# Entering a selective scan by tiles, with a layer norm and half of a softplus moved into its loop

### Which function is being tuned?

```python
x = silu(causal_conv(x, kern) + conv_b)          # 1024 channels, 512 tokens, 4 batches
x_dbl = einsum('bld,ed->ble', x, x_proj_w)
dt, Bm, Cm = x_dbl[..., :128], x_dbl[..., 128:144], x_dbl[..., 144:]
dt = softplus(einsum('blr,dr->bld', dt, dt_proj_w) + 2 * dt_proj_b)
deltaA = exp(dt[..., None] * -exp(A_log))
deltaB_u = dt[..., None] * Bm[:, :, None, :] * x[..., None]
states = scan(h = deltaA * h + deltaB_u)         # 16 states
y = sum(states * Cm[:, :, None, :], axis=-1) + x * D
x = layernorm(residual + einsum('bld,ed->ble', y * z, out_proj_w))
```

### Which lines change?

- Ahead of the loop, the sums for the step size's input are taken up tile by tile as the convolved tiles come (into PSUM bank 2), those for B and C likewise into bank 3. VectorE does the max(z, 0) of the first four tiles. The last steps of the softplus and the product with x are done for tiles 0 and 1, then 2 and 3.
- The softplus of batch 0's tiles 4 to 7, and the layer norm of the last batch ahead of the scan, move into iterations of batch 0's loop.
- In the loop, the softplus no longer uses VectorE: ScalarE makes 1 - (1 + e), and three DMAs that GpSimd issues (`accum_op=add`, half a batch each) add it to e, add the logarithm to max(z, 0) and add the rest. For first halves ScalarE then copies the sum from `du` to `dt`. That is done for all halves but batch 0's first, seven in all.
- The iterations of the next batch's projection, B, C, loads, output and residual shift by a few.

The diff, cut:

```diff
...
+        MEAN_FIRST, CENTER_FIRST, SQUARE_FIRST, VAR_FIRST = 10, 13, 14, 17
+        ROOT_FIRST, INVERSE_FIRST, SPREAD_FIRST, SCALE_FIRST = 19, 20, 23, 25
...
@@ -747,8 +763,10 @@
 
             def times_b(b, i):
                 k, (j, n) = UN * b + i, unit(i)
-                if i % 32 == 0:
-                    pool.wait_ge(s["du_ok"], 2 * b + i // 32 + 1)
+                if b == 0 and i in (0, NS, 2 * NS):
+                    pool.wait_ge(s["du_ok"], i // NS + 1)
+                elif i % 32 == 0:
+                    pool.wait_ge(s["du_ok"], 2 * b + i // 32 + 2)
                 wait_bc(pool, k)
                 pool.wait_ge(s["red_mm"], k + 1)
                 nc.gpsimd.tensor_tensor(dB[:, k % 4], du[:, j:j + 2],
...
+            def add_linear(b, h):
+                n = chain_of(b, h)
+                wait(pool, "sp_m", n + 1)
+                e = spe.rearrange("p (c t) -> p c t", c=4) if h == 0 else spe
+                nc.gpsimd.dma_start(e, row(du[:, 4:8]) if h else spm, accum_op=ALU.add).then_inc(s["sp_two"], 16)
+
+            def target(b, h):
+                return row(dt[:, b % 2, 4:8]) if h else row(du[:, 0:4])
+
+            def add_log(b, h):
+                wait(pool, "sp_l", chain_of(b, h) + 1)
+                nc.gpsimd.dma_start(target(b, h), spu, accum_op=ALU.add).then_inc(s["sp_two"], 16)
+
+            def add_rest(b, h):
+                n = chain_of(b, h)
+                pool.wait_ge(s["sp_two"], 32 * (n + 1))
+                nc.gpsimd.dma_start(target(b, h), spe, accum_op=ALU.add).then_inc(s["sp_sum"], 16)
...
+                b, p = k // UN, k % UN // 2
+                first = 1 if b else 3
+                if p in (first, first + 1, first + 3):
+                    (add_linear, add_log, None, add_rest)[p - first](b, 1)
+                if b + 1 < B and p in (23, 24, 26):
+                    (add_linear, add_log, None, add_rest)[p - 23](b + 1, 0)
...
+            def dt_first(c):
+                wait(act, "sp_r", c + 1)
+                nc.scalar.activation(spe[:, c * T:(c + 1) * T], psum[:, 4 + c % 2], ACT.Abs, bias=dtb2[:, c:c + 1]).then_inc(s["dt_ok"], 1)
...
+            def one_plus_next(b, h):
+
+                if h and b:
+                    act.wait_ge(s["sp_two"], 32 * (chain_of(b, 0) + 1))
+                ch.link(nc.scalar.activation(spu, spe, ACT.Identity, bias=1.0))
+
+            def minus_linear(b, h):
+
+                if h and b:
+                    act.wait_ge(s["db_ok"], UN * b)
+                to = du[:, 4:8] if h else spm
...
+            def log_next(b, h):
+                wait(act, "sp_m", chain_of(b, h) + 1)
+                nc.scalar.activation(spu, spu, ACT.Ln).then_inc(s["sp_l"], 1)
+
+            def dt_out(b):
+
+                act.wait_ge(s["sp_sum"], 16 * (chain_of(b, 0) + 1))
+                if b >= 2:
+                    act.wait_ge(s["y_mm"], 2 * B + b - 1)
+                nc.scalar.copy(dt[:, b % 2, 0:4], du[:, 0:4]).then_inc(s["dt_cp"], 1)
...
-                if c == 3:
-                    square_act(act, 2 * B - 1)
-                if c == 6:
-                    root_act(act, 2 * B - 1)
-            bc_out(0)
-            xdt_out(0)
-            dt_parts(0, 0)
-            dt_parts(0, 2)
-            exp_half(0, 0)
-            one_plus(0, 0)
-            dt_in(0, 4)
-            dt_in(0, 6)
             act.wait_ge(s["red_mm"], 4)
             skip_term(0, 0)
+            xdt_out(0)
+            for c in range(4):
+                dt_first(c)
+            exp_half(0, 0)
+            bc_out(0)
+            one_plus(0, 0)
             log_half(0, 0)
-            abs_half(0)
-            exp_half(0, 1)
-            one_plus(0, 1)
-            log_half(0, 1)
+            act.wait_ge(s["xd_ok"], 2)
             decay(0, 0, 0)
...
+                    if b == 0:
+                        if p == 0:
+                            dt_in(0, 4)
+                            dt_in(0, 6)
+                        if p == 1:
+                            abs_half(0)
+                        if p == 2:
+                            exp_half(0, 1)
+                            one_plus_next(0, 1)
+                        if p == SQUARE_FIRST:
+                            wait_dt(act, 0, 1)
+                            square_act(act, 2 * B - 1)
+                        if p == ROOT_FIRST:
+                            root_rows_act(act, 2 * B - 1)
+                    if p == (0 if b else 3):
+                        minus_linear(b, 1)
+                    if p == (1 if b else 4):
+                        log_next(b, 1)
+                    if b == B - 1 and p == SQUARE_LAST[0]:
+                        wait_dt(act, b, 1)
...
-                        if p in TAP_AT:
-                            first_tap(nx, TAP_AT.index(p))
+                        if p - 1 in x_at:
+                            first_tap(nx, x_at.index(p - 1))
                         if p == 19:
                             xdt_out(nx)
-                        if p == 20:
+                        if p == 23:
                             bc_out(nx)
-                        if p in (22, 23):
-                            dt_parts(nx, 2 * (p - 22))
-                        if p == 24:
+                        if p in (20, 21):
+                            dt_parts(nx, 2 * (p - 20))
+                        if p == 21:
                             exp_half(nx, 0)
-                        if p == 25:
-                            one_plus(nx, 0)
-                        if p == 26:
-                            log_half(nx, 0)
+                        if p == 22:
+                            one_plus_next(nx, 0)
+                            minus_linear(nx, 0)
+                        if p == 23:
+                            log_next(nx, 0)
                         if p in (27, 28):
                             dt_in(nx, 4 + 2 * (p - 27))
+                        if p == 28:
+                            dt_out(nx)
...
+            def rectify(c):
+                dve.wait_ge(s["dt_mm"], c + 1)
+                v.tensor_scalar(du[:, c], psum[:, 4 + c % 2], dtb2[:, c:c + 1], 0.0, ALU.add, ALU.max).then_inc(s["sp_r"], 1)
+
+            def log1p_rest():
+
+                dve.wait_ge(s["sp_a"], 1)
                 v.scalar_tensor_tensor(out=spe, in0=spu, scalar=-1.0, in1=spe, op0=ALU.add, op1=ALU.subtract).then_inc(s["sp_d"], 1)
...
-            def softplus_log(b, h):
-                dve.wait_ge(s["sp_d"], 2 * b + h + 1)
-                dve.wait_ge(s["sp_a"], 4 * b + 2 * h + 2)
-                ch.link(v.tensor_tensor(spu, spu, spe, ALU.subtract))
...
-            def softplus_sum(b, h):
...
-                v.tensor_tensor(d, r, spu, ALU.add).then_inc(s["sp_f"], 1)
+            def softplus_rest(g):
+
+                at = slice(1024 * g, 1024 * g + 1024)
+                two = slice(2 * g, 2 * g + 2)
+                dve.wait_ge(s["sp_d"], 1)
+                dve.wait_ge(s["sp_a"], 2)
+                ch.link(v.tensor_tensor(spu[:, at], spu[:, at], spe[:, at], ALU.subtract))
+                sums = spu[:, at].rearrange("p (c t) -> p c t", c=2)
+                v.tensor_tensor(dt[:, 0, two], du[:, two], sums, ALU.add).then_inc(s["sp_f"], 1)
+                dve.wait_ge(s["sp_f"], g + 1)
+                dve.wait_ge(s["c_sil"], 2 * g + 2)
+                v.tensor_tensor(du[:, two], dt[:, 0, two], xs[:, 0, two], ALU.mult).then_inc(s["du_ok"], 1)
...
-                if c == 2:
-                    center_dve(dve, 2 * B - 1)
-                if c == 6:
-                    scale_dve(dve, 2 * B - 1)
-            for h in range(2):
-                log1p_rest(0, h)
-                softplus_log(0, h)
-                softplus_sum(0, h)
-                times_dt(0, h)
+            for c in range(4):
+                rectify(c)
+            log1p_rest()
+            for g in range(2):
+                softplus_rest(g)
...
+                    if p == (8 if b else 12):
+                        times_dt(b, 1)
+                    if b == 0:
+                        if p == CENTER_FIRST:
+                            center_dve(dve, 2 * B - 1)
+                        if p == INVERSE_FIRST:
+                            inverse_last(-1)
+                        if p - SCALE_FIRST in (0, 1):
+                            scale_tiles(-1, p - SCALE_FIRST)
...
-                        if p == 0:
-                            log1p_rest(b, 1)
-                        if p == 2:
-                            softplus_log(b, 1)
-                        if p == 4:
-                            softplus_sum(b, 1)
-                        if p == 8:
-                            times_dt(b, 1)
...
-                        if p == 25:
-                            log1p_rest(nx, 0)
-                        if p == 27:
-                            softplus_log(nx, 0)
-                        if p == 28:
-                            softplus_sum(nx, 0)
...
+            def xdt_first(k):
```

(156 more changed lines are left out.)

10 lines of the change are left out of this document (5 added, 5 removed).

### Where does the old version spend its time?

The page is one execution under the profiler, slowest core; times in us unless marked ns, Lnnn a source line. Parts: engine busy times, 40 slices in busy tenths (PEclk is TensorE's granted clock), DMA queues, the critical chain, the costliest instruction groups (busy, mean ns, idle before and its releaser), DMA issues.

```text
span 2885.1 us, 33773 instructions
## 1 busy us (share of the span) xinstructions
PE 2553.2 (88%) x11970; PEld 1511.4 (52%) x12034; DVE 1924.4 (67%) x2254; ACT 1257.6 (44%) x2019; POOL 1396.8 (48%) x719
## 2 busy tenths in 40 slices
PE   6998939999998999989558789988998898999998
PEld 2454624444678999865123233333333343587776
DVE  4677865544655666556389799889989998722223
ACT  3443205531224665433436654564565444243333
POOL 0222338950050000240079999999999998122221
PEclk9999759989899999999879999999999999999999
DMA  6443774332065667541145455545545465200000
GB/s 216 135 142 99 88 107 96 87 95 88 12 231 194 239 236 251 188 129 50 52 118 166 135 149 162 161 141 172 173 143 157 145 215 152 126 0 15 15 1 30
DMA packets 277530, 368.51 MB, mean 128 GB/s; under 512 B 126816, under 2 KB 148320, under 8 KB 272256
## 3 DMA queue, kind: packets, MB, share of 16 engines
q1 hardware_dynamic: 271680, 341.28, 40.4%
q0 software_dynamic: 5120, 16.78, 1.6%
q10 hardware_dynamic: 576, 8.39, 0.7%
HBM read 314.74 MB, written 63.18 MB: 131 GB/s over the span
## 4 chain that ended last, share of the span: by engine, by line
PE 57%; DVE 18%; issue 6%; POOL 5%; SPq 5%; ACT 5%; DMA 3%; PEldq 0%; DVEq 0%; ACTq 0%; POOLq 0%; PEld 0%
PE psum L1896 8%; PE psum L2047 4%; PE psum L2048 4%; PE psum L1845 3%; DVE psum L1427 3%; DVE arena L1427 3%; SPq L2123 3%; POOL arena L754 3%; POOL arena L760 2%; PE psum L2849 2%; PE psum L2662 2%; PE psum L1741 2%; PE psum L1743 2%; PE psum L1742 2%; DVE arena L1432 2%
## 5 line engine op out<-in xcount | busy, mean ns | idle before, releaser
L754 POOL TENSOR_TENSOR arena<-arena 128x1024 f32<-128x1024 f32 x256 | 639.8, 2509 | 164.2 <-DVE arena L1417 111.1
L1896 PE MATMUL psum<-arena,cst 128*128 128x512 f32 x1024 | 515.0, 641 | 160.2 <-POOL arena L760 103.2
L995 ACT ACTIVATE psum<-arena,negA 128x512 f32<-128x512 f32 x512 | 333.3, 682 | 306.9 <-DVE arena L1427 266.6
L1896 PEld LDWEIGHTS psum<-arena,cst 128*128 128x128 f32 x1024 | 193.2, 200 | 464.9 <-issue 197.8
L1427 DVE TENSOR_TENSOR_SCAN arena<-psum,arena 128x512 f32<-128x512 f32 x256 | 310.2, 1212 | 62.1 <-ACT psum L995 52.1
L760 POOL TENSOR_TENSOR arena<-arena 128x1024 f32<-128x1024 f32 x128 | 311.9, 2437 | 14.5 <-DVE arena L1427 14.3
L1427 DVE TENSOR_TENSOR_SCAN psum<-psum,arena 128x512 f32<-128x512 f32 x256 | 297.6, 1207 | 25.1 <-POOL arena L754 24.1
L781 POOL TENSOR_TENSOR arena<-arena 128x512 f32<-128x512 f32 x64 | 92.3, 1443 | 324.4 <-ACT arena L1107 299.4
L1845 PE MATMUL psum<-arena 128*128 128x512 f32 x512 | 231.1, 595 | 1.3 <-PE psum L1845 0.8
L727 POOL DMA_INDIRECT arena<-o_scr,r_ix x32 | 34.8, 1088 | 370.0 <-DMA o_scr<-arena 360.7
L2211 POOL TENSOR_TENSOR arena<-arena,cst 128x512 f32<-128x512 f32 x64 | 76.9, 1230 | 276.6 <-DVE arena L2515 191.6
(11 more groups left out here) (335 smaller groups left out, 5148.1 us busy)
## 6 DMA issues: line engine op xcount, KB each, us to landing
arena<-bc_scr SPq DMA_DIRECT2D x256, 512.0 KB, 5.0
arena<-w_exp SPq DMA_DIRECT2D x23, 1408.0 KB, 6.1
arena<-in_gu SPq DMA_DIRECT2D x48, 512.0 KB, 5.0
arena<-in_inw SPq DMA_DIRECT2D x32, 512.0 KB, 3.9
arena<-in_dn SPq DMA_DIRECT2D x31, 512.0 KB, 6.9
x_scr<-arena SPq DMA_DIRECT2D x23, 512.0 KB, 6.3
arena<-x_scr SPq DMA_DIRECT2D x23, 512.0 KB, 7.2
o_scr<-arena SPq DMA_DIRECT2D x23, 512.0 KB, 5.9
```

The lines of the kernel that those rows point to most:

```text
L754: nc.gpsimd.tensor_tensor(dB[:, k % 4], du[:, j:j + 2], BC[:, k % RING, 0].unsqueeze(1).broadcast_to([P, 2, T]), ALU.mult).then_inc(s["db_ ...
L995: nc.scalar.activation(psum[:, bank], dt[:, b % 2, j + t], ACT.Exp, scale=negA2[:, at:at + 1]).then_inc(s["da_ok"], 1)
L1896: ins = mm(psum[:, t], ident, dB[:, k % 4, t], start=False, stop=(n == NS - 1), skip_group_check=True)
```

### What were the times without the change?

| | us |
|---|---|
| time, median of 3 runs (lowest to highest) | 2903.92 (2895.62 to 2904.71) |
| the profiled execution's own time | 2886.89 |
| its span | 2885.1 |
| TensorE busy | 2553.2 (88%) |
| VectorE busy | 1924.4 (67%) |
| GpSimd busy | 1396.8 (48%) |
| ScalarE busy | 1257.6 (44%) |

### Did it help?

The kernel now needs 1.6% less time.

| | before | after |
|---|---|---|
| median of 4 runs, us (lowest to highest) | 2899.77 (2889.46 to 2904.71) | 2848.55 (2840.28 to 2855.45) |
| ratio of after to before | | 0.9838, 95% interval 0.9814 to 0.9863 |
| profiled execution: span, us | 2885.1 | 2853.7 |

The change saves 51.2 us by the medians; by the interval, 40 to 54 us of 2899.77. The two profiled executions differ by only 31.4 us, because the code ahead of the scan, which is the same in both, ended 14.5 us later in the second one: its first convolution starts at 1364.84 us, against 1350.38. Over all eight profiled executions of this study that start lies between 1338.1 and 1364.8 us. So all that follows is measured within the block, from marks that the trace shows: the first convolution, the first scan, and the last product with C on VectorE (start at 2443.55 before, 2410.96 after).

A forecast was written before the change was run, and what follows sets the result against it. GpSimd was taken to set the loop, and a serial chain of conv, projections, softplus and first scan the stretch ahead of it. 2904 - 46 saved ahead + 5 taken back in the loop = 2863 us, range 2835 to 2890.

The forecast's parts named there:

- 46 us saved ahead of the loop: Entry, before the first scan: about 13, 11 and 22 us saved, together 46 us, all on the path.
- 5 us taken back in it: Scan's loop: takes back about 9 us, less where idle GpSimd time absorbs DMA issues; counted as 5 us.
- The convolutions: 13 us predicted: Entry: convolutions 3.38 us apart without the layer norm, so the eighth ends at 1376.3 instead of 1389.9; 13 us saved.
- From the last convolution to the softplus's rounding term: 11 us predicted: Entry: 29.11 us idle before the rounding term shrinks about 11 us, sums mostly done and rectifying off ScalarE.
- From the rounding term to the first scan: 22 us predicted: Entry: with four tiles instead of eight, about 12 of 34.6 us remain before the first scan; 22 us saved.
- 1 us back for each, 18 us: Loop: 18 wide VectorE passes of later batches go, each giving GpSimd 1 us back; 18 us saved.
- 23 us of issues predicted: Loop: 21 accumulating DMAs issued by GpSimd, priced at its indirect DMAs' 1088 ns each, cost 23 us.
- The way to a slower kernel that the prediction named: Loop: seven chains each stall GpSimd or ScalarE twice for 7.74 us; 108 us, giving 2966 us; slower given 0.07.
- What the moved work costs the loop: 4 us predicted: Loop: moved layer norm and second half fit idle time of VectorE, ScalarE and TensorE, costing perhaps 4 us.

### Why was the prediction right in direction and range, and where its steps missed?

The prediction of 2863 us said: 46 us saved ahead of the loop, 5 us taken back in it. Measured were 38.8 us saved (from the first convolution to the first scan, called the entry here) and another 8.3 us saved in the loop; the time is 2848.55 us. Two misses of opposite sign, 7 us and 13 us, stand behind a time that lay within the range; that they cancel in part is luck.

**The main cause of the outcome is the entry.** The first scan of batch 0 came 64.46 us after the first convolution instead of 103.25, and the loop, which took in what was moved away from in front of it, did not become longer (981.66 us against 989.92). Three parts were put back, one at a time: the layer norm among the convolutions lengthened the entry by 8.7 us (and the loop by 10.9, for a cause that stays open), ScalarE's work for tiles 4 to 7 ahead of the first decay by 13.2 us (the loop stayed at 981.85 us), and the sums for the step size, B and C behind the convolutions by 6.1 us (the loop 981.55). That is 28.0 of the 38.8 us. The other 10.8 us were not tried alone; by the trace, what is left for them are the two-tile steps at the end, the max(z, 0) on VectorE and VectorE's part of the second half.

**The convolutions: 13 us predicted, 9.0 measured.** The sizing was off. 3.38 us was taken as the distance of the convolutions, but that is the shorter of two distances that alternate: with no norm and no sums among them, the starts are 3.37, 4.08, 3.43, 4.08, 3.43, 4.08 and 3.43 us apart, and eight take 28.2 us and not 26. The interleaved sums add 2.3 us.

**From the last convolution to the softplus's rounding term: 11 us predicted, 10.9 measured** (29.1 to 18.2). With the sums put behind the convolutions 8.5 us of it came back.

**From the rounding term to the first scan: 22 us predicted, 18.9 measured.** The last two passes of VectorE ahead of the first scan meet GpSimd's first products and take 3.24 us each instead of 1.22, 4.0 us in sum.

**The step that failed is the price of a wide VectorE pass in the loop: "1 us back for each, 18 us".** With the softplus's additions put back on VectorE, three wide passes for each of seven halves, the loop took 1012.8 us, without any additions 963.7: 49.1 us for 21 passes, 2.34 us each. That is about what a pass takes alone (2.29 us): one engine's gain is the other's loss, and GpSimd's products were busy 43.8 us longer. So it is no small friction but, as a mean over the halves, nearly the whole length of the pass, added to the engine that sets the loop (GpSimd, busy 919.95 of its 981.66 us). The Trainium skill, "SBUF — State Buffer", section "Who interferes with whom", says that a VectorE instruction with two SBUF inputs contends with a GpSimd instruction that reads SBUF, as its second input comes through a read interface that the two share. The traces agree, with 2.09 us of GpSimd's time for each pass. The kernel before had it in view, as one such pass took 4464 ns in the loop against 2.29 us alone; the prediction read that as a loss of VectorE's, mostly.

**The DMAs that add in VectorE's place: 23 us of issues predicted, 21.0 us busy, 18.0 us of the loop's time.** The sum came out near, for a mixed reason. Cut to 16 columns, the DMAs cost 11.4 us: GpSimd was busy 17.5 us longer than without any and idle 6.1 us less, so its idle time absorbs a part of the issues. The full transfers cost 6.5 us more, as GpSimd then waits 8.8 us for the loads of B and C that come late beside them. These two sizes are from one execution each. The way to a slower kernel that the prediction named, a stall of GpSimd or ScalarE for one pair of units (7.74 us) at two places of every half's softplus, did not come about: the longest of GpSimd's three waits for a DMA was 4.1 us, and ScalarE shows none.

**What the moved work costs the loop: 4 us predicted, about 16 by the difference.** At the prices above, 18 passes fewer make the loop 42.1 us shorter and the DMAs 18.0 us longer; it became 8.3 us shorter, so some 15.8 us went into the moved work and the shifted iterations. The product of batch 0's second half with x, a wide VectorE pass that stood ahead of the loop before, is 2.3 us of that at the same price. The norm and ScalarE's part of the second half are not the rest: taking either out of the loop did not shorten it. The stretches that grew are pairs 16-23 of batches 1 and 2 (9.7 us in sum), to which ScalarE's steps for the next batch were moved forward, and pairs 8-15 of batch 0 (5.2 us), with two more convolutions and that product with x; they grew by about the same with the additions left out (to 63.7 and 63.8 us, and to 62.4 us). That these shifts are their cause is read from the trace and was not tried.

### What carries over to other kernels?

Work ahead of a pipelined loop can be paid in full (8.7 us here for a layer norm, 13.2 us for half of a softplus on ScalarE), while inside it the latter cost nothing that could be measured, as another engine sets the pace: let the first iteration wait only for its own tiles, and move the rest in. Before moving work between two engines, look at what it does to the engine that sets the loop: a wide VectorE pass with both operands in SBUF was, as a mean, worth its whole length on GpSimd, and a DMA that adds in flight, at about 0.9 us each (18.0 / 21), was the cheaper place for it. And read a cadence over two or more periods before multiplying it.

### What did the runs show of the hardware that was not expected?

- An accumulating DMA of 1 MB within SBUF took 8.1 to 13.9 us from issue to landing in the loop, beside broadcast loads of 512 KB with a median of 5.1 us; the issue itself kept GpSimd busy 0.85 to 1.3 us.
- Three executions whose loops hold nearly the same work took 981.66, 981.85 and 981.55 us for them, though single stretches of eight pairs differed by up to 4 us between them (59.9, 63.7 and 63.4 us for the first of batch 2); between these three, what one stretch took another gave back. It is no rule: with the layer norm taken out of it the loop took 992.61 us. The code ahead of the block ended up to 27 us apart over the eight executions.
